# A four-layer convolution and attention network on eight cores: mask pairs by transfer, a weight difference on GpSimd, attention 2's projection and masks moved, a bank of its own for a turn in attention 3

### What does this kernel compute?

```
x = x + conv(gn(x))                       # einsum('bchw,ocr,rhw->bohw', x, mat1 * Alpha, mask), rank 8
x = x + attention1(gn(x))                 # 256 pixels, 64 channels, softmax over pixels
t = tokens(x)                             # [256, 64]
t = t + attention2(ln(t))                 # causal, rope, 8 heads of 8, 4 key heads
t = t + experts2(ln(t))                   # 8 experts 64 -> 256 -> 64, exact gelu, 2 largest gates, softmax over the two
t = t + attention3(ln(t))                 # causal, one head of 64
t = t + experts3(ln(t))                   # as experts2, with a layer norm of its own and gains for each expert
x = image(t)
```

### Which lines change?

The first two mask pairs are spread by TensorE as before, from rows laid out otherwise; the other two (256 KB) come by a transfer with all rows, third in the queue, and are multiplied first. The subtraction of row 0 from experts 2's first weights leaves TensorE and ScalarE: a transfer brings row 0 to all partitions (2 x 256 KB written), and GpSimd subtracts, after the scores of attention 2's first half. The biases' products go ahead of attention 1's query, the centring of attention 2's weights is cut in two, its projection goes ahead of the second half's turn, and three masks of its second half go ahead of the first half's values. Experts 3's first weights are turned in banks 4 and 5 during attention 2's second half, all before the experts' first pass, and ScalarE copies them out. Attention 3's second turn is in bank 3 and no longer waits for the first half's residual. Fillers are taken out and put in.

```diff
...
+SPREAD = 2
...
-        mask_rows = sb("mask_rows", [128, 2 * HW])
+        mask_rows, mask_full = sb("mask_rows", [128, HW]), sb("mask_full", [128, NJ - SPREAD, HW])
         packs = {p: sb("pack_" + p, [128, width(p)]) for p in PACKS if p != "mask"}
-        w1 = [sb("w1_2", [128, EP, HID]), sb("w1_3", [128, EP, HID])]
+        w1, w1_first = [sb("w1_2", [128, EP, HID]), sb("w1_3", [128, EP, HID])], sb("w1_first", [128, EP, HID])
...
+                elif step == 1:
+                    pe.wait_ge(s.w1[1], 2)
...
+        def turned_at(h):
+            return bank((A3_BANK, HID_BANK + 1)[h])[:, A3_X:A3_X + PX]
...
...
         def third_turn(pe, h):
             pe.wait_ge(n.xn3, h + 1)
+            pe.transpose(turned_at(h), xn3[:, h, :, :].rearrange("p d c -> p (d c)"), ident).then_inc(n.x3_ps, 1)
+
+        def third_turned(dve, h):
+            dve.wait_ge(n.x3_ps, h + 1)
+            dve.tensor_copy(x3T[:, PX * h:PX * h + PX], turned_at(h)).then_inc(n.x3T, 1)
+
+        def third_projected(pe, h):
+            pe.wait_ge(n.x3T, h + 1)
             if h:
                 pe.wait_ge(g3.t, 1)
-            else:
-                pe.wait_ge(s.w1[1], 2)
-            pe.transpose(a3_bank(A3_X, PX), xn3[:, h, :, :].rearrange("p d c -> p (d c)"), ident).then_inc(n.x3_ps, 1)
-
-        def third_turned(dve, h):
-            dve.wait_ge(n.x3_ps, h + 1)
-            dve.tensor_copy(x3T[:, PX * h:PX * h + PX], a3_bank(A3_X, PX)).then_inc(n.x3T, 1)
-
-        def third_projected(pe, h):
-            pe.wait_ge(n.x3T, h + 1)
...
-        W1_BANKS = ((1, 7), (0, 0))
-
-        def w1_at(l, e):
-            return bank(W1_BANKS[l][e // 2])[:, HID * (e % 2):HID * (e % 2) + HID], e % 2 == 0
-
-        WARM = {"start": 13, "masks": 1, "variance": 2, "convolved": 1, "group": 4}
-        MASK_BANKS = (1, 2, 3, 5)
+        W1_BANKS = (4, 5)
+
+        def w1_at(e):
+            return bank(W1_BANKS[e // 2])[:, HID * (e % 2):HID * (e % 2) + HID], e % 2 == 0
+
+        WARM = {"start": 13, "spread": 3, "group": 4}
+        MASK_BANKS, MASK_ORDER = (1, 2), (2, 3, 0, 1)
...
         def _(sp):
             sp.dma_start(Xg[:, :], a["x"][:, 0:HW]).then_inc(ld.x, 16)
             sp.dma_start(packs["conv"][:, :], a["conv"]).then_inc(load["conv"], 16)
+            sp.dma_start(mask_full[:, :, :], a["mask"].rearrange("p (j x) -> p j x", j=NJ)[:, SPREAD:, :]).then_inc(ld.mask_full, 16)
             sp.dma_start(packs["front"][:, :], a["front"]).then_inc(load["front"], 16)
             sp.dma_start(packs["attn1"][:, :], a["attn1"]).then_inc(load["attn1"], 16)
             sp.dma_start(packs["ident"][:, :], a["ident"]).then_inc(load["ident"], 16)
             sp.dma_start(packs["attn1v"][0:C, :], a["attn1v"][0:C, :]).then_inc(load["attn1v"], 16)
             sp.dma_start(packs["bias"][:, :], a["bias"]).then_inc(load["bias"], 16)
             sp.dma_start(packs["attn2"][:, :], a["attn2"]).then_inc(load["attn2"], 16)
+            sp.dma_start(packs["late"][:, :], a["late"]).then_inc(load["late"], 16)
             for r in range(2):
                 sp.dma_start(w1[0][half_rows(r), :, :].rearrange("p e k -> p (e k)"), a["w1_2"][half_rows(r), EP * HID * r:EP * HID * (r + 1)])\
                     .then_inc(ld.w1_2, 16)
-            sp.dma_start(packs["late"][:, :], a["late"]).then_inc(load["late"], 16)
+                sp.dma_start(w1_first[half_rows(r), :, :].rearrange("p e k -> p (e k)"),
+                             a["w1_2"][0:1, EP * HID * r:EP * HID * (r + 1)].to_broadcast([C, EP * HID])).then_inc(ld.w1_first, 16)
             for r in range(2):
                 sp.dma_start(w1[1][half_rows(r), :, :].rearrange("p e k -> p (e k)"), a["w1_3"][half_rows(r), EP * HID * r:EP * HID * (r + 1)])\
                     .then_inc(ld.w1_3, 16)
             gp.wait_ge(s.turn_lng, 2)
             for h in range(HALF):
                 ln_root(gp, 0, h)
+            gp.wait_ge(ld.w1_2, 32)
+            gp.wait_ge(ld.w1_first, 32)
+            gp.wait_ge(b.s, 1)
+            for i in range(2):
+                part_of = slice(2 * i, 2 * i + 2)
+                gp.tensor_tensor(wc1[0][:, part_of, :], w1[0][:, part_of, :], w1_first[:, part_of, :], ALU.subtract).then_inc(s.w1[0], 1)
             ln_root(gp, 1, 0)
...
-            for j in range(NJ):
+            for j in range(SPREAD):
                 for r in range(2):
-                    last = pe.matmul(bank(MASK_BANKS[j])[half_rows(r), 0:HW], ones[ROW * j:ROW * j + 1, 0:C],
-                                     mask_rows[ROW * j:ROW * j + 1, HW * r:HW * r + HW], start=True, stop=True, tile_position=(ROW * j, C * r))
+                    at = C * r + ROW * j
+                    last = pe.matmul(bank(MASK_BANKS[j])[half_rows(r), 0:HW], ones[at:at + 1, 0:C], mask_rows[at:at + 1, :],
+                                     start=True, stop=True, tile_position=(at, C * r))
             last.then_inc(s.mask_ps, 1)
-            keep_warm(pe, 0, WARM["masks"])
-            pe.wait_ge(s.gn1_mv, 1)
-            keep_warm(pe, 0, WARM["variance"])
-
-            pe.wait_ge(load["front"], 16)
-            for h in range(HALF):
-                pe.matmul(bank(4)[half_rows(h), 0:PX], fold[half_rows(h), :], Xg[half_rows(h), PX * h:PX * h + PX],
-                          start=True, stop=False, skip_group_check=True)
-            for j in range(NJ):
-                pe.wait_ge(s.conv_w, j + 1)
-                pe.wait_ge(s.xm, j + 1)
+            keep_warm(pe, 0, WARM["spread"])
+            for i, j in enumerate(MASK_ORDER):
+                if i == NJ - 1:
+                    pe.wait_ge(load["front"], 16)
+                    for h in range(HALF):
+                        pe.matmul(bank(4)[half_rows(h), 0:PX], fold[half_rows(h), :], Xg[half_rows(h), PX * h:PX * h + PX],
+                                  start=False, stop=False, skip_group_check=True)
+                pe.wait_ge(s.conv_w, i + 1)
+                pe.wait_ge(s.xm, i + 1)
                 for h in range(HALF):
                     last = pe.matmul(bank(4)[half_rows(h), 0:PX], conv_w[:, j, :], xm[:, j, PX * h:PX * h + PX],
-                                     start=False, stop=(j == NJ - 1), skip_group_check=True)
+                                     start=(i == 0), stop=(i == NJ - 1), skip_group_check=True)
             last.then_inc(s.y_ps, 1)
...
-            keep_warm(pe, 0, WARM["convolved"])
...
+            def centred_weights(h):
                 pe.wait_ge(load["attn2"], 16)
                 pe.wait_ge(s.cent, 1)
                 pe.wait_ge(s.wvo, 1)
                 qk_cols, v_cols = slice(0, QK * HD), slice(QK * HD, (QK + NKV) * HD)
-                for h in range(HALF):
-                    w = part("attn2", "wqkv")[half_rows(h), :]
-                    halves_in = w[:, qk_cols].rearrange("p (n k d) -> p n k d", n=QK, k=2)
-                    to = bank(7)[half_rows(h), :]
-                    halves_out = to[:, QK * HD:2 * QK * HD].rearrange("p (n k d) -> p n k d", n=QK, k=2)
-                    pe.matmul(to[:, qk_cols], cent[half_rows(h), :], w[:, qk_cols], start=True, stop=True, skip_group_check=True)
-                    for k in range(2):
-                        pe.matmul(halves_out[:, :, k, :], cent[half_rows(h), :], halves_in[:, :, 1 - k, :], start=True, stop=True, skip_group_check=True)
-                    last = pe.matmul(to[:, 2 * QK * HD:QKV], cent[half_rows(h), :], w[:, v_cols], start=True, stop=True, skip_group_check=True)
-                last.then_inc(s.wc_ps, 1)
+                w = part("attn2", "wqkv")[half_rows(h), :]
+                halves_in = w[:, qk_cols].rearrange("p (n k d) -> p n k d", n=QK, k=2)
+                to = bank(7)[half_rows(h), :]
+                halves_out = to[:, QK * HD:2 * QK * HD].rearrange("p (n k d) -> p n k d", n=QK, k=2)
+                pe.matmul(to[:, qk_cols], cent[half_rows(h), :], w[:, qk_cols], start=True, stop=True, skip_group_check=True)
+                for k in range(2):
+                    pe.matmul(halves_out[:, :, k, :], cent[half_rows(h), :], halves_in[:, :, 1 - k, :], start=True, stop=True, skip_group_check=True)
+                last = pe.matmul(to[:, 2 * QK * HD:QKV], cent[half_rows(h), :], w[:, v_cols], start=True, stop=True, skip_group_check=True)
+                if h:
+                    last.then_inc(s.wc_ps, 1)
...
-            def first_weights(l, e):
-
-                to, start = w1_at(l, e)
-                if l == 0:
-                    pe.wait_ge(ld.w1_2, 32)
-                    pe.wait_ge(s.cent, 2)
-                    if e == 0:
-                        pe.wait_ge(s.b1T, 1)
-                    if e == 2:
-                        pe.wait_ge(s.wc, 1)
-                if l == 1 and e == 0:
-                    pe.wait_ge(ld.w1_3, 32)
-                    pe.wait_ge(s.turn_lng, 2)
-                    pe.wait_ge(b.ex, 3)
-                if l == 1 and e == 2:
-                    pe.wait_ge(s.w1[1], 1)
+            def first_weights(e):
+
```

(145 more changed lines are left out.)

### What does the profiler show before the change?

The page is one execution under the profiler, slowest core; times in us unless marked ns, Lnnn a source line. Parts: engine busy times, 40 slices in busy tenths (PEclk is TensorE's granted clock), DMA queues, the critical chain, the costliest instruction groups (busy, mean ns, idle before and its releaser), DMA issues.

```text
span 70.9 us, 1748 instructions; the slowest of 8 cores (69.8 to 70.9 us)
## 1 busy us (share of the span) xinstructions
PE 64.5 (91%) x675; PEld 41.9 (59%) x675; DVE 36.1 (51%) x127; ACT 31.2 (44%) x70; POOL 19.9 (28%) x61
## 2 busy tenths in 40 slices
PE   5999997999989997896999999999979999999950
PEld 2332562576545662554677786777634897788830
DVE  0210833440376279275598557636585774593340
ACT  0814002257443603628964534179201597537500
POOL 6667005750033000003006001490038306803000
PEclk9999999999999999999999999999999999999999
DMA  0959899983000000000000000000000000000000
GB/s 3 201 139 198 175 203 230 185 303 139 0 0 5 0 0 14 0 0 0 0 5 0 9 0 0 0 6 13 0 0 0 0 0 0 0 9 19 0 0 19
DMA packets 2244, 3.32 MB, mean 47 GB/s; under 512 B 724, under 2 KB 1724, under 8 KB 2236
## 3 DMA queue, kind: packets, MB, share of 16 engines
q1 hardware_dynamic: 2160, 3.20, 20.3%
q0 software_dynamic: 64, 0.01, 0.2%
q10 hardware_dynamic: 12, 0.01, 0.1%
HBM read 3.13 MB, written 0.07 MB: 45 GB/s over the span
## 4 chain that ended last, share of the span: by engine, by line
PE 84%; DVE 6%; ACT 3%; issue 2%; POOL 1%; DVEq 0%
PE PS L306 13%; PE PS L389 12%; PE PS L235 12%; PE PS L744 6%; PE PS L363 3%; PE PS L410 3%; ACT b_P L1039 3%; PE PS L834 3%; PE PS L825 3%; PE PS L660 2%; PE PS L641 2%; PE PS L759 2%; PE PS L798 2%; PE PS L487 1%; PE PS L277 1%
## 5 line engine op out<-in xcount | busy, mean ns | idle before, releaser
L246 POOL TENSOR_TENSOR ln_rstd<-ln_mv,nhalf 128x1 f32<-128x1 f32 x8 | 4.4, 551 | 27.0 <-DVE ln_mv L241 27.0
L235 PE MATMUL PS<-const-bfloat16-1.0 128*128 128x512 bf16 x29 | 11.1, 495 | 0.8 <-PEq L1374 0.8
L314 ACT ACTIVATE m_hid<-PS 128x512 f32<-128x512 f32 x16 | 8.8, 592 | 4.3 <-PE PS L306 4.3
L306 PE MATMUL PS<-m_xT,wc 64*128 64x128 f32 x128 | 10.5, 287 | 0.0
L389 PE MATMUL PS<-m_hid,w 128*64 128x128 f32 x128 | 9.2, 280 | 0.0
L306 PEld LDWEIGHTS PS<-m_xT,wc 64*128 64x128 f32 x128 | 8.6, 187 | 0.5 <-issue 0.3
L389 PEld LDWEIGHTS PS<-m_hid,w 128*64 128x64 f32 x128 | 6.8, 136 | 1.6 <-issue 1.1
L399 DVE SCALAR_TENSOR_TENSOR m_tmp<-PS,pack_late,m_gb 128x128 f32<-128x128 f32 x16 | 4.9, 346 | 5.5 <-ACT m_gb L368 3.1
L235 PEld LDWEIGHTS PS<-const-bfloat16-1.0 128*128 128x128 bf16 x29 | 3.4, 124 | 5.1 <-issue 4.5
L357 POOL COPY m_spread<-m_gate 128x512 f32<-128x512 f32 x4 | 2.4, 609 | 9.7 <-DVE m_gate L352 9.7
L1180 DVE TENSOR_REDUCE b_turned<-PS 128x8 f32<-128x1024 f32 (+1 forms) x2 | 3.5, 1761 | 1.8 <-PE PS L795 1.4
(11 more groups left out here) (198 smaller groups left out, 112.5 us busy)
## 6 DMA issues: line engine op xcount, KB each, us to landing
w<-in_w_dram SPq DMA_DIRECT2D x4, 256.0 KB, 6.5
w<-in_w_dram SPq DMA_DIRECT2D x2, 512.0 KB, 9.0
pack_attn<-in_attn_dram SPq DMA_DIRECT2D x1, 240.0 KB, 3.2
pack_late<-in_late_dram SPq DMA_DIRECT2D x1, 152.0 KB, 6.6
pack_conv<-in_conv_dram SPq DMA_DIRECT2D x1, 130.0 KB, 2.5
Xg<-in_x_dram SPq DMA_DIRECT2D x1, 128.0 KB, 2.2
pack_front<-in_front_dram SPq DMA_DIRECT2D x1, 97.5 KB, 3.2
pack_attn<-in_attn_dram SPq DMA_DIRECT2D x1, 97.5 KB, 3.3
```

Source lines behind the costliest of these rows:

```text
L235: pe.matmul(bank(at), one.to_broadcast([128, 128]), one.to_broadcast([128, 512]), start=True, stop=True, skip_group_check=True)
L246: gp.tensor_tensor(lrstd[:, i, h, 0:1], mv[:, i, h, 1:2], nhalf[:, 0:1], ALU.pow).then_inc(n.rstd[i], 1)
L306: last = pe.matmul(bank(HID_BANK + 2 * step + r)[:, PX * i:PX * i + PX], wc1[l][half_rows(r), e, 128 * c:128 * c + 128], xpT[half_rows(r), ...
L314: act.activation(hid[:, k, at:at + 2 * CH, :].rearrange("p i x -> p (i x)"), bank(HID_BANK + 2 * step + r), ACT.Gelu)\
```

### How fast was the old version?

| | |
|---|---|
| time, median of 3 (lowest, highest) | 72.83 us (72.74, 72.88) |
| time of the profiled execution | 72.74 us |
| its span, slowest of 8 cores (all: 69.8 to 70.9) | 70.9 us |
| granted TensorE clock, all cores | 0.996 to 1.000 |
| TensorE busy | 64.5 us, 91% |
| VectorE, ScalarE, GpSimd busy | 36.1, 31.2, 19.9 us |
| TensorE's share of the chain that ended last | 84% |
| HBM read | 3.13 MB |

### What did the forecast say?

Before attention 2's second half it took TensorE's program order as the bound, its matmuls running nearly without a break. 3.2 + 0.8 - 0.2 = 3.8 us saved, so 72.83 becomes 69.0 us, 8 times in 10 between 67.9 and 70.6.

### Did it help?

Change in run time: +1.2%.

| | before | after |
|---|---|---|
| time, median (lowest, highest) | 72.83 us (72.74, 72.88) | 76.96 us (73.50, 80.89) |
| ratio to the kernel before, 95% interval | | 1.0115 [1.0074, 1.0156] |
| time of the profiled execution | 72.74 us | 73.81 us |
| its span, slowest of 8 cores | 70.9 us | 72.0 us |
| core records with a granted clock under 0.99 | 0 of 8 (0 of 320 beside the experiments) | 12 of 40 |

A core record is one core in one execution. The ratio rests on the executions of 73.50 and 73.81 us; in the others, of 80 to 81 us, one to three cores were granted a clock of 0.848 to 0.871 and their spans were 78.2 to 79.1 us.

What follows compares the result with a forecast made beforehand.

Steps and rivals of the forecast that it cites:

- the front and attention 1: Ahead of attention 2's second half: earlier mask products 1.0 us, moved bias products 0.6, experts 2's first weights 1.6; 3.2 us saved.
- the middle: Masks moved ahead give 0.4 us, experts 3's weights partly under exponentials 0.9, a later residual loses 0.5; net 0.8 us saved.
- attention 3: Turn no longer waits for the 0.30 us residual, but scores pulled ahead and added fillers delay other links: 0.2 us worse.
- the front: Two mask products run earlier if 256 KB land by about 6 us, half the spreading goes, fewer fillers: about 1.0 us.
- experts 2's weights: Experts 2's first weights leave TensorE's path, less two fillers and the softmax latency they covered: 1.6 us saved.
- the clock: TensorE's granted clock: the prediction has no term for it and gives it no size.
- Bias products moved into a wait: Bias products, about 0.6 us from 13.35 us on, move into a wait: 0.6 us saved.
- GpSimd's subtraction of row 0: Subtraction for experts 2's first weights costs GpSimd about 2.4 us, in a stretch where it idles.
- The way named for a slower end: Added 768 KB hold back masks and packs over 4 us while GpSimd slows VectorE: about 73.6 us; slower 0.04.

### Why was the prediction wrong?

The prediction was 69.0 us; the kernel took 1.15% [0.74, 1.56] more than before, about 73.7 us, and the direction was missed. It summed 3.2 us for the front and attention 1, 0.8 for the middle, and took 0.2 off for attention 3.

**The main cause: the gains did not come, not even on a core at full clock, and on other cores the clock fell on top of that.** From the convolution's statistics to the end a core at full clock took 59.13 us against 59.47 before, and the statistics came 0.24 us later (9.30 against 9.06 us, mean of eight cores). So 0.1 us was left of 3.8, and these 3.7 us are the larger part of the miss. The slowest of the eight cores sets the time, and it was one whose TensorE had dropped from 2.4 to 1.2 GHz for about 3 us: 71.7 and 72.0 us of span in the two executions behind the ratio, where the slowest core at full clock took 70.8. Without these cores the time would have been about 72.6 us by estimate (the time lies 1.8 us above the longest span), 0.2 us under the kernel before; the drops added about 1 us. (With ten fillers more the changed kernel took 72.80 to 73.16 us in the eight executions without a low core, so even then it was no faster.) With the masks spread by TensorE again, all else as changed, no core of 80 records fell and the kernel took 72.40 us, a ratio of 0.9964 [0.9941, 0.9986].

The steps that failed, by what they took from the sum: attention 3 (1.4 us), the front and experts 2's weights (0.9 us each), the middle (0.6 us), and the clock, which had no term (about 1 us).

- **Attention 3, forecast 0.2 us worse from scores pulled ahead and fillers: right in sign, but it became 1.59 us worse.** The turn itself no longer waited for the residual, but the scores of the second half stood ahead of experts 3's token turn, with a filler between. Before, ScalarE's copy of the turned tokens ran beside these scores; now TensorE waited for it (0.29 us, and 0.14 ahead of the logits), and the first half's scores, pulled ahead of the last outputs, moved the last outputs, and with them VectorE's products and its maximum, behind them (read from the chain of waits, not run apart). With TensorE's old order and fillers put back 0.8 us returned: 58.33 us from statistics to end. The other 0.6 us of the shortfall was not run apart.
- **Front, 1.0 us forecast for two mask products ahead of the spreading, with fewer fillers: 0.1 us came.** The 256 KB were to land by about 6 us. On six of eight cores VectorE could start only between 6.2 and 7.1 us: the transfer took 3.3 to 5.4 us, where the pack of 130 KB had taken 2.5 before. And where it landed early enough for VectorE to start at 5.0 and 5.2 us, TensorE became the limit: spreading, three fillers and ten matmuls took at least 3.00 us against 3.15 before. The changed front alone in the kernel before gave 1.0009 [0.9980, 1.0039]. What did come is 0.33 us between the statistics and attention 1's query, where a filler of 0.39 us was taken out, and the 0.24 us of the late masks goes off it.
- **Experts 2's first weights leave TensorE, 1.6 us forecast: mis-sized, 0.7 us came.** Query, masks and softmax stayed, and TensorE now ran two fillers and half of the centring where it had run weights; half of the centring ran when the first exponential had already ended, so that the first turn of the probabilities started 0.65 us after that end. The stretch from scores to attention 2's first turn shrank by 0.48 + 0.21 us. The projection placed ahead of the second token turn cost little; putting the turn first won 0.18 us, and with it the clock fell in 29 of 48 core records.
- **Middle, attention 2's masks and experts 3's weights placed earlier, 0.8 us forecast: 0.24 us came.** From attention 2's first turn to attention 3's first. The masks moved ahead and the weights moved under the exponentials are in it; they were not run apart. The prediction's own figures for the weights, 2.4 us of which 1.3 remain, leave 1.1 us and not the 0.9 it counted; the smaller figure was still too much.
- **Bias products moved into a wait, 0.6 us: right.** From query to scores 1.38 us against 2.01.
- **The clock, a term put at nothing.** The prediction subtracted matmuls and fillers from TensorE's program and counted the idle time that took their place as gain or as harmless; of the granted clock it says nothing. One core fell to 1.2 GHz at 55 us, at a cost of 1.5 us, after TensorE had been busy 4.83 of the 6 us from 48 to 54 us, where a core of the kernel before had been busy 5.45. The Trainium skill, TensorE: Matmul & The Clock Gate, Part 1, says that activity releases the throttle and that the gate follows how busy the array has been. The traces agree in direction, with 1.00 and 0.50 as the two levels, but they hold counterexamples core by core: another core with the same 4.83 us stayed at 1.00, and in a kernel with more fillers one fell at 11 us after being busy 3.97 of 4 us. That more work in the waits prevents the drops is shown by a pair of runs that differ only in fillers: with masks, token turn and attention 3 in their old order the kernel took 75.41 us and the clock was under 0.99 in 28 of 40 core records; with nine fillers more it took 71.91 us and none of 48 fell. The changed kernel itself with ten fillers more still had 4 low records of 96.
- **GpSimd's subtraction of row 0, 2.4 us off the path: right.** It took 2.5 us, and with it and its 512 KB still in place the kernel with orders restored and fillers added was 1.0% faster than before. So the added traffic for row 0 and the subtraction are not the cause.
- **The way named for a slower end, transfers that hold back masks and packs by over 4 us while GpSimd slows VectorE, 73.6 us: its number is near the measured one by luck.** The masks did come late, by up to about 1 us and not 4, and the pack behind them landed 5.1 to 5.4 us after its issue, against 2.8 to 3.8 before; with the changed front alone this moved no time. What brought the time to 73.7 us were the lost gains and the clock.

What stays open: which waits let the clock fall, and on which core. The kernels themselves differ in it: each of the 24 executions of the changed kernel and of four variants of it (tokens turned first; attention 3 in its old order; both, with the masks spread by TensorE; three fillers more in the front) had a low core, and none of 40 of the kernel before. With the masks spread by TensorE attention 3 has the same instructions and waits as in the changed kernel, and no drop in 80 records; with the transfer and six fillers in the front it had 8 of 32 at 0.976. With seven fillers more in attention 3 there were 4 of 96, the profiled one of them in the front. The changed front alone in the kernel before had none of 80. So both stretches take part; how they combine was not settled. In the two kernels that turn the tokens first without added fillers, seven profiled cores fell near 20 us, and they are the seven whose mask spreading began after 6.0 us; none of the nine that began earlier fell there. So the moment at which a core starts counts there. In the changed kernel this order does not hold: its two low cores began at 5.07 and 5.33 us, and others began later and stayed up. Where the deep drops (0.85 to 0.87) lie was not seen, as no profile caught one.

### What carries over to other kernels?

Before matmuls are taken from a TensorE-bound chain, follow each stage to the wait that will end it then: of 3.8 us forecast 0.1 us reached the end. Mark also where TensorE will stand still instead: its idle time can cost the clock, and with eight cores one that falls sets the time. Move work off TensorE and put fillers into each new wait in the same step, then count the cores whose granted clock is below 0.99 over several executions, since the five here had one to four of eight. A transfer that must land in the first 6 us is a bet on the slowest core's queue, and an instruction pulled forward on one engine is worth only what the next engine's copy does not have to wait for.

### What did the runs show of the hardware?

- The granted clock fell while TensorE was fully busy, and not in an idle stretch: core 3 of the changed kernel stood still for 0.3 us between 6 and 7 us, was fully busy from 7 to 10 us at 2.4 GHz, and was at 1.2 GHz from about 10.7 us, for about 3 us. With ten fillers more core 6 was busy 3.97 of the 4 us from 6 to 10 us and fell at 11 us all the same.
- A drop can last longer: with the tokens turned first a core that had been busy 1.62 of 2 us at 17 to 19 us ran at 1.2 GHz from 20 to 26 us. It fell once more, at 57 us for 3 us, and its work from the convolution's statistics to the end took 63.01 us, against 58.95 on a core that stayed at 1.00.
- The same program with the same waits falls on one core and not on another: 4.83 us busy of 48 to 54 us on cores 0 and 6 of the changed kernel, and only core 6 fell.
- The same kernel's cores begin their work up to 1.2 us apart, and it is TensorE's first fillers that part them. In the kernel before, the thirteen fillers ahead of the mask spreading took 5.71 us on core 3 and 4.52 us on core 7. On core 3 the last eleven of them took 4.90 us, 0.45 us each, although the granted clock reads 1.00 there; later ones of the same kind took 0.27 us each.

```profile
1.57 4.90 PE L235 MATMUL PS<-const-bfloat16-1.0 128*128 128x512 bf16 x11
...
7.02 0.82 PE L235 MATMUL PS<-const-bfloat16-1.0 128*128 128x512 bf16 x3
```

Spans of single cores are therefore compared from a common instruction on, and not from the first.
